# A five-layer gated graph network on eight cores: other orders of loads and instructions, plain fp32 in the closing convolution

## The edit

Units run in plain rotation (graph k % 4, layer k // 4). The loads keep one queue and get another order. `ps_t` and `ps_p` have two banks each and the gates one each; the h part of units 0 and 1 is written early, that of unit 1 into banks that are otherwise `ps_t0` and `ps_p1`. The rounding of `u` reads PSUM directly and VectorE takes its remainder, where a copy `u_raw` and GpSimd were used. The closing convolution takes plain fp32 operands: 2 matmuls for `g` and 2 for `y` in each graph, with no rounding and no remainders. The order of every engine is written out call by call. At the start there are 12 and 3 warm-up matmuls (128x128 fp32) in place of 6, at the end 4 in place of 7. The core of the diff:

```diff
-    graph = [0, 1, 2, 3, 0, 1, 2, 0, 3, 1, 0, 2, 3, 0, 1, 2, 3, 1, 2, 3]
...
+    def graph(k):
+        return k % B
+    def layer(k):
+        return k // B
...
-        ps_hn = [bank("ps_hn0"), bank("ps_hn1")]
-        ps_in = [bank("ps_in0"), bank("ps_in1")]
-        ps_r, ps_z, ps_p, ps_t = bank("ps_r"), bank("ps_z"), bank("ps_p"), bank("ps_t")
-        u_bank = [ps_z, ps_hn[1], ps_in[1], ps_hn[0], ps_hn[1]]
...
+        ps_r, ps_z, ps_hn, ps_in = bank("ps_r"), bank("ps_z"), bank("ps_hn"), bank("ps_in")
+        ps_t0, ps_t1, ps_p0, ps_p1 = bank("ps_t0"), bank("ps_t1"), bank("ps_p0"), bank("ps_p1")
+        t_bank = [(ps_t0, ps_t1)[k % 2] for k in range(UNITS)]
+        p_bank = [(ps_p0, ps_p1)[k % 2] for k in range(UNITS)]
+        t_bank[2], p_bank[1] = ps_t1, ps_p0
+        r_bank, hn_bank = [ps_r] * UNITS, [ps_hn] * UNITS
+        r_bank[1], hn_bank[1] = ps_t0, ps_p1
+        u_bank = [ps_in, ps_t1, ps_t1, ps_t1, ps_t1]
+        end_t, end_g, end_y = [ps_t0, ps_t1] * 2, [ps_p0, ps_p1] * 2, [ps_hn, ps_r, ps_in, ps_z]
...
+            def load_x(c):
                 sp.dma_start(xs[c][:], x[c]).then_inc(in_x[c], 16)
             def load_adj(c):
                 sp.dma_start(adjs[c][:], adj[c]).then_inc(in_adj[c], 16)
-            load(0)
+            def load_adj_t(c):
+                sp.dma_start(adjts[c][:], adj_t[c]).then_inc(in_adj_t[c], 16)
+            load_x(0)
+            sp.dma_start(wr[:], w_recur).then_inc(in_recur, 16)
+            load_x(1)
+            load_x(2)
+            load_adj(0)
             sp.dma_start(wf[:], w_first).then_inc(in_first, 16)
-            load(1)
-            sp.dma_start(wr[:], w_recur).then_inc(in_recur, 16)
-            load_adj(0)
-            load(2)
+            load_adj(1)
+            load_x(3)
+            load_adj(2)
             sp.dma_start(wm[:], w_rest).then_inc(in_rest, 16)
-            load_adj(1)
-            load(3)
-            for c in range(2, B):
-                load_adj(c)
+            load_adj(3)
...
             sp.dma_start(wt[:], w_tail).then_inc(in_tail, 16)
-            for c in range(B):
-                sp.dma_start(adjts[c][:], adj_t[c]).then_inc(in_adj_t[c], 16)
-            for c in range(B):
-                sp.wait_ge(out_done[c], 1)
+            load_adj_t(0)
+            load_adj_t(1)
+            load_adj_t(2)
+            load_adj_t(3)
+            for c in (0, 1, 2, 3):
+                if c < 2:
+                    sp.wait_ge(y_by_pool[c], 1)
+                else:
+                    sp.wait_ge(y_by_dve[c], 1)
                 sp.dma_start(out[c], y[c][:]).then_inc(stored, 16)
             sp.wait_ge(stored, 16 * B)
...
+            def warm_up(count):
                 for _ in range(count):
-                    nc.tensor.matmul(bank[:, 0:P], warm[:], warm[:], start=True, stop=True)
+                    nc.tensor.matmul(ps_p0[:, 0:P], warm[:], warm[:], start=True, stop=True)
+            def keep_up(count):
+                pe.wait_ge(z_done, UNITS)
+                for _ in range(count):
+                    nc.tensor.matmul(ps_z[:, 0:P], warm[:], warm[:], start=True, stop=True)
...
@@ -208,634 +189,446 @@
                 pe.wait_ge(in_first, 16)
                 if l:
                     pe.wait_ge(in_rest, 16)
-                if l >= 3:
-                    pe.wait_ge(rhn_done, l - 2)
+                    pe.wait_ge(t_lo, 4 * l - 2 if l > 1 else 4)
                 nc.tensor.matmul(u_bank[l][:, 0:W3], w, w_ih_t, start=True, stop=True).then_inc(u_ready, 1)
...
+            def flip(k):
+                c = graph(k)
+                if layer(k) == 0:
                     pe.wait_ge(ident_done, 1)
-                    if c < BY_VECTOR:
-                        pe.wait_ge(h0_done, c + 1)
-                    else:
-                        pe.wait_ge(h0_by_act, c - BY_VECTOR + 1)
-                if 0 < s <= B:
-                    pe.wait_ge(t_hi, s)
-                    pe.wait_ge(t_lo, s)
-                for t in range(K):
-                    last = nc.tensor.transpose(tile(ps_t, t), tile(h[c] if layer[s] else h0[c], t), ident[:])
+                    pe.wait_ge(norm1_by_dve[c], H0)
+                else:
+                    pe.wait_ge(h_done, k - B + 1)
+                if 2 <= k <= 3:
...
+                if k == 5:
+                    pe.wait_ge(u_lo_done, 2)
+                if k > 5:
...
+            def gather_hi(k):
+                c = graph(k)
+                if layer(k) == 0:
                     pe.wait_ge(nhi_first, c + 1)
-                    pe.wait_ge(edge_done, c + 1)
+                    pe.wait_ge(edge_done[c], 1)
+                else:
+                    pe.wait_ge(t_hi, k + 1)
+                if 1 <= k <= 2:
+                    pe.wait_ge(p_lo_done, k)
+                if k == 3:
+                    pe.wait_ge(rhn_done, 2)
+                if k > 3:
+                    pe.wait_ge(p_lo_done, k - 1)
                 for i in range(K):
-                    nc.tensor.matmul(ps_p[:, 0:N], tile(n_hi[c], i), edge[c][:, i * N:(i + 1) * N],
+                    nc.tensor.matmul(p_bank[k][:, 0:N], tile(n_hi[c], i), edge[c][:, i * N:(i + 1) * N],
                                      start=(i == 0), stop=False)
-                if layer[s]:
-                    pe.wait_ge(t_lo, s + 1)
-                else:
...
-            def gate_h(o, q, c, stop):
-                by_hi(o[:, 0:N], tile(v_hi, q), tile(v_lo, q), h_hi[c][:], True)
-                by_lo(o[:, 0:N], tile(v_hi, q), h_lo[c][:], stop)
-            def gate_m(o, q, s, start):
-                l = layer[s]
-                by_hi(o[:, 0:N], tile(u_hi[l], q), tile(u_lo[l], q), p_hi[s % 2][:], start)
-                pe.wait_ge(p_lo_done, s + 1)
-                return by_lo(o[:, 0:N], tile(u_hi[l], q), p_lo[s % 2][:], True)
...
-            def z_and_in(s):
-                gate_m(ps_z, 1, s, False).then_inc(z_ready, 1)
-                if s == 1:
-                    pe.wait_ge(u_copied, 3)
-                if s >= 2:
...
+            def gate_h(o, q, k, stop):
+                c = graph(k)
+                nc.tensor.matmul(o[:, 0:N], tile(v_hi, q), h_hi[c][:], start=True, stop=False)
+                nc.tensor.matmul(o[:, 0:N], tile(v_lo, q), h_hi[c][:], start=False, stop=False)
+                return nc.tensor.matmul(o[:, 0:N], tile(v_hi, q), h_lo[c][:], start=False, stop=stop)
+            def gate_p_hi(o, q, k, start):
+                l, c = layer(k), graph(k)
+                pe.wait_ge(p_hi_done, k + 1)
+                if c == 0:
+                    pe.wait_ge(u_hi_done, l + 1)
+                    pe.wait_ge(u_lo_done, l + 1)
+                nc.tensor.matmul(o[:, 0:N], tile(u_hi[l], q), p_hi[c][:], start=start, stop=False)
+                nc.tensor.matmul(o[:, 0:N], tile(u_lo[l], q), p_hi[c][:], start=False, stop=False)
+            def gate_p_lo(o, q, k):
+                pe.wait_ge(p_lo_done, k + 1)
+                return nc.tensor.matmul(o[:, 0:N], tile(u_hi[layer(k)], q), p_lo[graph(k)][:], start=False, stop=True)
+            def hn(k):
+                h_split(k)
+                if k >= 2:
+                    pe.wait_ge(rhn_done, k)
+                gate_h(hn_bank[k], 2, k, True).then_inc(hn_ready, 1)
...
+            def r_h(k):
+                h_split(k)
+                if k >= 2:
+                    pe.wait_ge(r_done, 1 if k == 2 else k)
+                gate_h(r_bank[k], 0, k, False)
+            def r_hi(k):
+                gate_p_hi(r_bank[k], 0, k, False)
+            def r_lo(k):
+                gate_p_lo(r_bank[k], 0, k).then_inc(r_ready, 1)
+            def z_h(k):
+                h_split(k)
+                if k:
+                    pe.wait_ge(z_done, k)
+                gate_h(ps_z, 1, k, False)
+            def z_p(k):
+                gate_p_hi(ps_z, 1, k, False)
+                gate_p_lo(ps_z, 1, k).then_inc(z_ready, 1)
+            def new_p(k):
+                if k:
+                    pe.wait_ge(cand_done, k)
+                gate_p_hi(ps_in, 2, k, True)
+                gate_p_lo(ps_in, 2, k).then_inc(in_ready, 1)
...
             def conv_g(c):
-                if c == 2:
-                    pe.wait_ge(r_done, STEPS)
+                pe.wait_ge(in_adj_t[c], 16)
+                pe.wait_ge(h2_by_act[c], 1)
+                if c < 2:
+                    pe.wait_ge(p_lo_done, UNITS - 1 + c)
+                else:
+                    pe.wait_ge(g_done[c - 2], 1)
                 if c == 3:
-                    pe.wait_ge(z_done, STEPS)
-                pe.wait_ge(h2_hi_done[c], 1)
-                pe.wait_ge(at_hi_done, c + 1)
-                pe.wait_ge(at_lo_done, K * (c + 1))
+                    pe.wait_ge(end_by_dve[c], H2_TILE1)
                 for i in range(K):
-                    part = slice(i * N, (i + 1) * N)
-                    nc.tensor.matmul(ps_g[c][:, 0:N], tile(h2_hi[c], i), at_hi[c][:, part], start=(i == 0), stop=False)
```

(244 more changed lines are left out.)

600 lines of the change are left out of this document (171 added, 429 removed).

## The program it belongs to

```python
h = relu(layernorm(x))                      # x: 32 graphs, 256 nodes, 128 channels
A = (adj != 0)
for l in range(5):                          # gated recurrent cell on each node
    m = h @ weight[l]
    agg = einsum('bij,bid->bjd', A, m)
    i_r, i_z, i_n = split(agg @ w_ih.T + b_ih)
    h_r, h_z, h_n = split(h @ w_hh.T + b_hh)
    r, z = sigmoid(i_r + h_r), sigmoid(i_z + h_z)
    n = tanh(i_n + r * h_n)
    h = (1 - z) * n + z * h
x = x + h * mask
h = relu(layernorm(x))
d = (sum(adj, -1) + 1e-5) ** -0.5
x = x + (d * adj * d) @ (h @ w_conv) + bias
```

## The kernel as it stood

| | us |
|---|---|
| time before, median of 2 runs | 87.41 (87.22 to 87.6) |
| the profiled execution, its own time | 86.77 |
| its span, slowest core (core 4) | 85.0 |
| spans of the eight cores | 83.7 to 85.0 |
| TensorE matmul busy | 75.5 (89%) |
| VectorE busy | 67.2 (79%) |
| ScalarE busy | 58.7 (69%) |
| GpSimd busy | 57.9 (68%) |
| TensorE's share of the chain that ended last | 76% |

### Its profile

The page is one execution under the profiler, slowest core; times in us unless marked ns, Lnnn a source line. Parts: engine busy times, 40 slices in busy tenths (PEclk is TensorE's granted clock), DMA queues, the critical chain, the costliest instruction groups (busy, mean ns, idle before and its releaser), DMA issues.

```text
span 85.0 us, 1802 instructions; the slowest of 8 cores (83.7 to 85.0 us)
## 1 busy us (share of the span) xinstructions
PE 75.5 (89%) x572; PEld 71.5 (84%) x572; DVE 67.2 (79%) x206; ACT 58.7 (69%) x165; POOL 57.9 (68%) x88
## 2 busy tenths in 40 slices
PE   5851699999999999999999999999999997598970
PEld 5720676989999999999999999999999996597860
DVE  0340884788999779988998899878988898999790
ACT  6005341989887878998889889976876868475800
POOL 3213548099982999499798976799576697889400
PEclk9999555999999999999999999999999999999995
DMA  1989998000000000000000000000000000000034
GB/s 31 207 197 292 305 316 285 36 0 0 0 8 4 0 0 4 8 0 0 4 0 0 0 8 0 0 0 0 0 0 8 4 0 0 0 0 4 0 109 137
DMA packets 2889, 4.18 MB, mean 49 GB/s; under 512 B 320, under 2 KB 1600, under 8 KB 2880
## 3 DMA queue, kind: packets, MB, share of 16 engines
q1 hardware_dynamic: 2880, 4.07, 16.6%
HBM read 3.55 MB, written 0.52 MB: 48 GB/s over the span
## 4 chain that ended last, share of the span: by engine, by line
PE 76%; DVE 11%; DMA 7%; SPq 2%; issue 1%; DVEq 0%
DMA adjs<-adj 7%; PE ps_p L243 6%; PE ps_p L250 6%; PE ps_r L195 6%; PE ps_r L194 6%; PE ps_r L198 6%; PE ps_z L195 5%; PE ps_z L194 5%; PE ps_z L198 5%; PE ps_t L230 5%; PE ps_hn L213 3%; PE ps_hn L194 3%; PE ps_hn L198 3%; PE ps_hn L195 3%; PE ps_in L198 3%; PE ps_in L194 3%
## 5 line engine op out<-in xcount | busy, mean ns | idle before, releaser
L900 POOL TENSOR_TENSOR h_lo<-h,h_hi 128x256 fp32r<-128x256 f32 x16 | 11.8, 739 | 9.4 <-ACT h_hi L475 9.2
L910 POOL TENSOR_TENSOR zh<-z_g,h 128x256 f32<-128x256 f32 x20 | 15.3, 764 | 1.1 <-ACT z_g L465 0.9
L459 ACT ACTIVATE r_g<-ps_r,b_rz 128x256 f32<-128x256 f32 x20 | 9.5, 475 | 3.5 <-PE ps_r L198 3.3
L453 ACT ACTIVATE p_hi<-ps_p 128x256 fp32r<-128x256 f32 x20 | 7.7, 385 | 4.2 <-PE ps_p L250 4.2
L243 PE MATMUL ps_p<-edge,n_hi 128*128 128x256 f32 x40 | 8.4, 293 | 2.2 <-DVE edge L620 2.2
L662 DVE TENSOR_TENSOR h<-zh,ps_in 128x256 f32<-128x256 f32 x20 | 8.4, 421 | 2.4 <-POOL zh L910 1.8
L471 ACT ACTIVATE ps_in<-ps_in,wr 128x256 f32<-128x256 f32 x20 | 9.0, 450 | 1.9 <-DVE ps_in L649 1.5
L641 DVE SCALAR_TENSOR_TENSOR rhn<-ps_hn,wr,r_g 128x256 f32<-128x256 f32 x20 | 9.5, 477 | 0.1
L465 ACT ACTIVATE z_g<-ps_z,b_rz 128x256 f32<-128x256 f32 x20 | 9.4, 472 | 0.0
L655 DVE SCALAR_TENSOR_TENSOR ps_in<-z_g,ps_in 128x256 f32<-128x256 f32 x20 | 8.4, 422 | 1.2 <-ACT ps_in L471 1.2
L230 PE MATMUL ps_t<-ident,h 128*128 128x128 f32 x40 | 7.9, 280 | 1.2 <-DVE h L602 1.2
(11 more groups left out here) (150 smaller groups left out, 281.5 us busy)
## 6 DMA issues: line engine op xcount, KB each, us to landing
adjs<-adj SPq DMA_DIRECT2D x4, 256.0 KB, 6.9
adjts<-adj_t SPq DMA_DIRECT2D x4, 256.0 KB, 7.4
xs<-x SPq DMA_DIRECT2D x4, 128.0 KB, 4.7
out<-y SPq DMA_DIRECT2D x4, 128.0 KB, 1.8
wf<-w_first SPq DMA_DIRECT2D x1, 256.0 KB, 3.1
wm<-w_rest SPq DMA_DIRECT2D x1, 256.0 KB, 5.9
wt<-w_tail SPq DMA_DIRECT2D x1, 196.0 KB, 7.3
wr<-w_recur SPq DMA_DIRECT2D x1, 195.0 KB, 5.1
```

The costliest lines, as they stand in the source:

```text
L459: nc.scalar.activation(r_g[s % 2][:], ps_r[:, 0:N], ACT.Sigmoid, bias=b_rz[:, 0:1]).then_inc(r_done, 1)
L900: nc.gpsimd.tensor_tensor(h_lo[graph[s]][:], h[graph[s]][:], h_hi[graph[s]][:].bitcast(F32), ALU.subtract).then_inc(h_lo_done, 1)
L910: nc.gpsimd.tensor_tensor(zh[s % 2][:], z_g[s % 2][:], h[graph[s]][:], ALU.mult).then_inc(zh_done, 1)
```

## Measured

Slower: a run takes 1.6% more time than it did.

| | before | after |
|---|---|---|
| time, median | 87.58 us (10 runs, 87.17 to 88.28) | 89.01 us (11 runs, 88.67 to 89.68) |
| ratio, 95% interval | | 1.0159 (1.0121 to 1.0197) |
| span of the slowest core | 85.0 us | 87.2 us |
| VectorE busy | 67.2 us | 69.9 us |
| GpSimd busy | 57.9 us | 45.2 us |

A forecast was written before the change was run, and what follows sets the result against it. The prediction took TensorE, full from 16 to 70 us, as the bound: 87.4 - 2.0 (start) + 0.8 (middle) - 1.3 (end) = 84.9, set at 84.7 us for a steadier clock; 8 times in 10 between 82.8 and 87.0.

The forecast's parts named there:

- So the middle can't shrink; only the start and the end can, and they carry the sum.: From 16 to 70 us TensorE is busy without a gap and the units' matmuls stay, so gains come only outside it.
- the term for the middle: Between start and end: gaps from one bank for each gate and the new orders give back 0.8 us.
- The start gains 2.0 us: Up to unit 0's first gate matmul from p: earlier adjacency loads and remainder of u save 2.0 us, up to 3 on core 4.
- The end gains 1.3 us: After the last gate matmul: without remainders in the closing convolution, the last graph's result comes about 1.3 us earlier.
- The strongest way to end slower: In the middle TensorE waits 0.25 us for single gate banks in each of 16 units, ending at 88.5 us; slower: 0.08.
- The path's own terms: Starting time 87.4 us, start gain 2.0, end gain 1.3, and 0.25 us of gate-bank waiting in each of 16 units.

## Afterwards

### Why the prediction was wrong

- **Main cause.** The change moved the candidate from PSUM to SBUF. The two VectorE operations that make the new state from it, `new_part` (candidate times `z - 1`) and `new_h` (GpSimd's `zh`, which is `z` times the old state, minus that), then read both operands from SBUF. Where such an operation meets a GpSimd operation of 128x256 that started first, it does not finish: in 12 cases read it ends 0.27 to 0.29 us after GpSimd's does, and it takes up to 1.03 us instead of 0.42. In the kernel before none of the 40 such operations took over 0.5 us, in the changed kernel 14 did. Their means rose from 422 and 421 to 554 and 540 ns, 5.1 us of VectorE on the path that feeds TensorE. That move by itself, in the kernel before, raised the time from 87.2 to 93.9 us. With GpSimd's two operations of each unit cut to 16 columns, the changed kernel took 86.28 us instead of 89.01, while the kernel before did not move under the same cut (87.39 against 87.23 us).
- The Trainium skill states this rule in "SBUF — State Buffer", section "SBUF: two separate sides": VectorE and GpSimd share a port pair as an exclusive lock, which a VectorE operation with two SBUF inputs needs against a GpSimd operation that reads SBUF. The traces agree: in the kernel before, where one operand lay in PSUM, all 20 `new_h` took 410 to 423 ns, though GpSimd was busy for 57.9 us of the span. GpSimd operations on a few columns did not hold VectorE: beside one of 1.65 us on 128x8, `new_h` and `new_part` took 0.42 us each.
- **"So the middle can't shrink; only the start and the end can, and they carry the sum."** This step failed: the term for the middle. A full TensorE means that nothing can be won there, and the prediction booked 0.8 us for gaps from the single gate banks and the new orders. The middle, from the first to the last gate matmul on the gathered `p`, grew by 4.86 us (57.10 to 61.96). Of these, 3.35 us went when GpSimd was cut short. TensorE's work there did not grow (476 matmuls before, 467 after); what kept it fed changed. The diff showed the cause (`cand[graph(k)]` where `ps_in` stood), and the prediction did not price it.
- **The other 1.5 us of the middle** are lost before 40 us: with GpSimd cut, TensorE starts 179 matmuls from 16 to 40 us against 198 in the kernel before, and 254 against 256 from 40 to 70. The largest waits are on orders and banks. TensorE waits 1.14 us before 18.26 us for the `hn` bank, behind a layer norm of graph 3 (1.06 us) that stands ahead in VectorE's order, and 0.33 us for the remainder of `u`, which is now VectorE's (0.84 us in the changed kernel). That layer norm stands beside an uncut GpSimd operation, and those of graphs 0 and 1 took 0.59 us in the kernel before with GpSimd quiet, so a part of this too may be VectorE held. These are read from the trace; no run undid them, and the cause of this part stays open. The rotation of the graphs is not it: put into the kernel before by itself, it left TensorE as full from 16 to 40 us as before (199 matmuls). It is this part that the prediction's 0.8 us stood for, and it was under-sized.
- **The start gains 2.0 us.** Right in direction, too large: 1.30 us on the slowest cores, and 0.94 us by the medians of all eight. The estimate had the loads as the limit, adjacency used at 8.0 and the remainder of `u` taken at 11.3 us. They came at 10.09 and 12.39, and the trace shows VectorE as the limit: busy 3.00 of 3.00 us from 9 to 12, with the normalisations of graphs 0 to 2 each 1.0 us long beside a GpSimd operation, where those of graphs 0 and 1 took 0.59 before with GpSimd quiet. So VectorE was held in the start as well. TensorE's granted clock stayed at 1.00 on the traced core; before it had been at 0.50 from 9 to 12 on the core traced then, and at 1.00 on core 0, whose first gate matmul from `p` came at 13.54 us and not at 14.38.
- **The end gains 1.3 us.** This held: from the last gate matmul to the last instruction it took 12.16 us against 13.52, 1.36 less. Plain fp32 in the closing convolution costs TensorE about the same, as the prediction had it: for the last graph 1.10 and 0.68 us for its two products, against 0.88 and 0.84. That the gain comes from the remainders, which are gone from the last graph's chain, fits, but the orders of the end changed too and no run separates them.
- **The strongest way to end slower: 0.25 us for a single gate bank in each of 16 units, 88.5 us.** The measured 89.01 us is near that, by luck: the waits for gate banks that the trace shows are one of 1.1 us (`hn`) and one of 0.2 us (`z`), not one in each unit, and with GpSimd cut short TensorE was full from 40 to 70 us with single gate banks in place. The path's own terms also give 88.1 us (87.4 - 2.0 - 1.3 + 16 x 0.25) and not 88.5.

### What to carry to other kernels

Before moving a buffer from PSUM to SBUF to free a bank, count which VectorE operations then have all their operands in SBUF, and whether GpSimd runs beside them: here one such buffer cost 6.7 us of 87 when it was moved by itself. In a profile the sign is an operation whose maximum lies up to the length of a GpSimd operation above its minimum, while its mean looks like a slightly slower instruction. The median stood still in the changed kernel (426 ns, where 14 of 40 were held) and rose to 615 ns in the kernel before with the candidate in SBUF, where 26 of 40 were. A full engine tells where nothing is to be won, not that nothing can be lost: price what feeds it, too.

### What was not expected of the hardware

- VectorE's held operations end at nearly the same distance after GpSimd's, 0.27 to 0.29 us in the 12 cases read in the changed kernel. The longest, 1.03 us at 49.79 us, started 0.05 us before one GpSimd operation ended and was held through the whole of the next.
- One operand in SBUF is enough, if nothing of the operation lies in PSUM: in the kernel before, a cast of 128x512 from SBUF to SBUF took 0.42 us at 44.72 and 0.79 us at 41.84, and ended 0.29 us after the GpSimd operation beside it.
- GpSimd pays as well: its 256-column operations took 0.73 us when they started alone, and 0.88 to 0.98 us in several cases where such a VectorE operation was under way. At 62.01 us VectorE's started 0.05 us ahead of GpSimd's: it took its usual 0.43 us, and GpSimd's took 0.98.
- Cutting GpSimd's busy time between 16 and 70 us from 42.8 to 26.1 us gave the kernel with PSUM operands nothing measurable (ratio 1.0012), though its trace has 1.8 us of VectorE waiting for `zh`.
